# A decoder layer on one core: one timed list of steps, and normalising and masking on other engines

**Profiler page.** One profiled execution on the slowest core, in us unless ns is written; L12 is line 12 of the kernel. 1 busy time (PEld: TensorE's weight loads), 2 busy tenths in 40 slices (PEclk: granted clock), 3 DMA queues, 4 the chain that ended last, 5 costly groups with the idle time before them and its releaser, 6 DMA issues. The chain is left out here.

```text
span 1020.0 us, 16351 instructions
## 1 busy us (share of the span) xinstructions
PE 754.3 (74%) x4590; PEld 513.7 (50%) x4590; DVE 690.5 (68%) x3925; ACT 471.4 (46%) x922; POOL 312.7 (31%) x302
## 2 busy tenths in 40 slices
PE   3077394168888887398888878299888888869897
PEld 2013232134566455274666446175566556658786
DVE  4071499548995899168985879258994899598300
ACT  2006163126634764147633754146734674555453
POOL 5000113102242426033332416124242415434443
PEclk8559577567998999598988879798988999899999
DMA  4536202520010005500010003500001001100000
GB/s 99 58 35 255 23 3 47 64 33 8 1 15 10 7 22 59 63 2 12 1 19 7 8 24 42 67 13 13 1 3 22 7 2 14 12 6 1 0 6 6
DMA packets 31525, 27.79 MB, mean 27 GB/s; under 512 B 2196, under 2 KB 30792, under 8 KB 31048
## 3 DMA queue, kind: packets, MB, share of 16 engines
q1 hardware_dynamic: 31431, 26.71, 16.7%
HBM read 10.59 MB, written 1.05 MB: 11 GB/s over the span
## 5 line engine op out<-in xcount | busy, mean ns | idle before, releaser
L1060 DVE TENSOR_REDUCE nmax<-bank 128x1 f32<-128x512 f32 x256 | 166.1, 684 | 168.6 <-PE bank L623 167.8
L992 POOL TENSOR_TENSOR hh<-xe_mem 128x512 f32<-128x512 f32 x128 | 163.0, 1275 | 351.1 <-ACT xe_mem L768 345.9
L623 PE MATMUL bank<-KS,QS 96*128 96x512 bf16 x256 | 113.1, 477 | 95.4 <-DMA QS<-kq_p 90.8
L1115 DVE MATCH_REPLACE8 Sc<-top_next,Sc 128x77 f32<-128x77 f32 x768 | 160.8, 221 | 0.0
L768 ACT ACTIVATE xe_mem<-bank 128x512 f32<-128x512 f32 x128 | 76.3, 596 | 154.9 <-PE bank L747 154.7
L753 PE MATMUL bank<-hh,w_sb 128*128 128x256 f32 x512 | 139.6, 397 | 10.6 <-POOL hh L992 10.6
L747 PE MATMUL bank<-x2T,w_sb 128*128 128x256 f32 x512 | 141.9, 402 | 4.7 <-issue 3.3
L747 PE MATMUL bank<-xeT,w_sb 128*128 128x256 f32 x512 | 137.3, 392 | 0.0
L814 ACT ACTIVATE pool_mem<-bank 128x512 f32<-128x512 f32 x192 | 105.9, 624 | 28.7 <-PE bank L639 20.3
L753 PEld LDWEIGHTS bank<-hh,w_sb 128*128 128x128 f32 x512 | 99.0, 199 | 34.7 <-POOL hh L992 15.9
L1120 DVE MAX8 top_next<-Sc 128x8 f32<-128x77 f32 x768 | 116.1, 223 | 0.0
(11 more groups left out here) (129 smaller groups left out, 960.4 us busy)
## 6 DMA issues: line engine op xcount, KB each, us to landing
w_sb<-in_w SPq DMA_DIRECT2D x3, 2048.0 KB, 13.5
KS<-kq_p SPq DMA_DIRECT2D x36, 128.0 KB
QS<-kq_p SPq DMA_DIRECT2D x36, 128.0 KB
pool_mem<-qc_p SPq DMA_DIRECT2D x72, 64.0 KB
pool_mem<-in_x SPq DMA_DIRECT2D x4, 256.0 KB, 3.0
pool_mem<-in_pe SPq DMA_DIRECT2D x4, 256.0 KB, 3.3
xu<-in_x SPq DMA_DIRECT2D x8, 128.0 KB, 11.7
out<-yT SPq DMA_DIRECT2D x8, 128.0 KB, 1.8
```

The source lines that it names most:

```text
L623: mm(bank_in_turn(place, name, x, i)[:, :], QS[0:KR, head(g, j), q0:q0 + P], KS[0:KR, head(g, j), :], start=True, stop=True).then_inc(s["s ...
L992: tt(hh[:, i % 2, :], sg[:, i % 2, :], h3s[:, i % 2, :], ALU.mult).then_inc(s["hidden_done"], 1)
L1060: v.tensor_reduce(nmax[:, g, j, t:t + 1], ring[place % RING][:, :], AX.X, ALU.max, negate=True).then_inc(s["maxed"], 1)
L1115: v.match_replace(tile, top, tile, TAKEN).then_inc(s["select_step"], 1)
```

**Starting point.**

| | before |
|---|---|
| timed runs | 1030.24 us (1028.14 to 1032.11) |
| the profiled execution: span of its instructions | 1020.0 us (no time of its own is recorded) |
| mean granted TensorE clock | 0.851 |
| TensorE busy (PE) | 754.3 us, 74% |
| VectorE busy (DVE) | 690.5 us, 68% |
| ScalarE busy (ACT) | 471.4 us, 46% |
| GpSimd busy (POOL) | 312.7 us, 31% |
| instructions | 16351 |

**Computes.**

```python
# self-attention, post-norm
q, k, v = heads(x + pe)                        # three 128x128 projections with bias
out = softmax(q @ k.T / sqrt(8)) @ v           # per head, 512 x 512
h   = out @ wo + bo + (x + pe)
x   = layernorm(x + layernorm(h) * gamma + beta)
# cross-attention to the 77 context rows, the 32 largest scores of each row alone
s   = (Q @ K.T) / sqrt(8);  w = softmax(top_k(s, 32))
x   = layernorm(x + (w @ V_selected) @ Wo.T + bo)
# mixture of experts, two of eight for each token, computed densely
comb = top-2 gate of softmax(x @ wg), renormalised
out  = sum_e comb[:, e] * ((silu(x @ w1[e]) * (x @ w3[e])) @ w2[e])
x    = layernorm(x + out)
```

**Patch.** The loop goes: one list of 8 units is laid out in Python by times in microseconds, sorted by these times, and every engine walks it unrolled. Units 0 and 1 start at 0 and 22, later ones every 92 from 100 on, and the experts of each unit have a stretch of their own. Steps are finer, so that the parts of one step on different engines can stand at different places. An expert's scaled input is made one expert at a time into two buffers (before: all eight at once), with all of it on GpSimd (before: half on ScalarE). Normalising goes to ScalarE as a scale and a shift, the shift and the epsilon to GpSimd; the mask is marked by ScalarE and multiplied in by GpSimd; the splitting of the maxima (now into two parts, not three) and the gate's arithmetic go to GpSimd. Exponentials, cross queries and cross weights no longer share all of their memory, several small tiles have more buffers, and the cross-attention of unit 0 accumulates in the experts' bank.

```diff
-def run(eng, walk):
-    walk(prologue(), None)
-    with eng.Fori(2, B) as b:
-        walk(body(b), body(b, 1))
-    walk(epilogue(), body(B - 1))
+LEAD = 100
+SLOT = 92
+START = (0, 22) + tuple(LEAD + SLOT * n for n in range(NU - 2))
+END = LEAD + SLOT * (NU - 2)
...
+FFN = ((171, 265), (268, 326), (331, 418), (423, 510), (515, 602), (607, 690), (696, END + 84), (END + 94, END + 150))
...
+def plan():
+    steps = []
+    def put(t, name, u, i=0):
+        steps.append((t, len(steps), name, u, i))
...
+    def experts(g):
+        t0, t1 = FFN[g]
+        places = spread(t0, t1, [1] * (TILES[g] + 3), tensor_free)
+        for e in range(E):
+            t = places[per_expert(g) * e] - 4
+            for dt, name in ((0, "xsc"), (2.4, "xturn"), (3.2, "xet")):
+                put(t + dt, name, g, e)
+        for n in range(TILES[g]):
+            for dt, name in ((0, "w1"), (0.7, "silu"), (0.9, "w3"), (1.6, "h3"), (2, "hid")):
+                put(places[n] + dt, name, g, n)
...
+    return [step[2:] for step in sorted(steps)]
...
 # normalising: VectorE before, ScalarE after
-                for t in range(T):
-                    last = v.tensor_scalar(dst[:, t, :], hres[:, t, :], mv[:, t, 0:1], rstd[:, t:t + 1], ALU.subtract, ALU.mult)
+                for t in range(T):
+                    last = copy(dst[:, t, :], hres[:, ln, t, :], scale=rstd[:, ln, t:t + 1], bias=shift[:, ln, t:t + 1])
...
 # root of the variance, GpSimd
-                tt(rstd[:, :], veps[:, :], neg_half[:, :], ALU.pow).then_inc(s[result], 1)
+                link(ts(veps[:, ln, :], mv[:, ln, :, 1], EPS, None, ALU.add))
+                link(tt(rstd[:, ln, :], veps[:, ln, :], neg_half[:, :], ALU.pow))
+                for t in range(T):
+                    last = ts(shift[:, ln, t:t + 1], mv[:, ln, t, 0:1], rstd[:, ln, t:t + 1], -1.0, ALU.mult, ALU.mult)
...
 # masking: VectorE before, ScalarE and GpSimd after
-                            v.scalar_tensor_tensor(Ec[:, rows, :].rearrange("p a b -> p (a b)"),
-                                                   Sc[:, x.par, rows, :].rearrange("p a b -> p (a b)"), TAKEN,
-                                                   Ec[:, rows, :].rearrange("p a b -> p (a b)"), ALU.is_equal,
-                                                   ALU.mult).then_inc(s["masked"], 1)
+                elif name == "taken":
+                    act.wait_ge(s["select_step"], 56 * nth(x, i, G))
...
+                    nc.scalar.activation(part, part, ACT.Relu, scale=2.0 / TAKEN, bias=minus_one[:, :]).then_inc(s["marked"], 1)
...
+                elif name == "mask":
...
+                    tt(Ec[:, rows, :], Ec[:, rows, :], Sc[:, x % 2, rows, :], ALU.mult).then_inc(s["masked"], 1)
...
 # scaling of the experts' inputs, GpSimd
+                elif name == "xsc":
...
+                    tt(xe[:, i % 2, 0:nt, :], x2[:, first:first + len(us), :, :].rearrange("p u t d -> p (u t) d"),
+                       comb[:, first:first + len(us), :, i].rearrange("p u t -> p (u t)").unsqueeze(2).to_broadcast([P, nt, P]),
+                       ALU.mult).then_inc(s["xe_done"], 1)
```

More of the change, by code:

```diff
@@ L51 @@
 KR = 96
-KM = KR + PARTS
+MP = 2
+KM = KR + MP
 SCALE = float(HD) ** -0.5
@@ L61 @@
 NET = 8
-NF = E * FC // 2
 NST = PARTS * PARTS
+LN1, LN2, LN3, LN4 = range(4)
+GROUPS = tuple((u,) for u in range(NU))
+GROUP_OF = [next(g for g, us in enumerate(GROUPS) if u in us) for u in range(NU)]
+TILES = [16 * len(us) for us in GROUPS]
+TILE0 = [sum(TILES[:g]) for g in range(len(GROUPS) + 1)]
 def head(g, j):
     return 8 * (g // 2) + 2 * j + g % 2
[L71 to L90, removed]
@@ L93, in at @@
[L93 to L115, removed]
-    steps = []
[L117 to L120, removed]
@@ L123, in named @@
[L123 to L147, removed]
@@ L148 @@
[L148 to L203, removed]
@@ L206, in schedule_rest @@
[L206 to L215, removed]
@@ L218, in prologue @@
[L218 to L227, removed]
@@ L230, in body @@
[L230 to L237, removed]
@@ L241 @@
[L241 to L264, removed]
-        spread(numbered(left, "select_value", 0, G), later(END_VALUE[0])),
-        spread(named(left, *JOINS), END_JOIN[0]),
-        spread(named(last, "first_value") + numbered(last, "first_max", 0, G), END_FIRST),
-        spread(numbered(last, "select", 0, 4 * G), END_SELECT[1]),
-        spread(numbered(last, "select_turn", 0, G), END_VALUE[1]),
-        spread(numbered(last, "select_value", 0, G), later(END_VALUE[1])),
-        spread(named(last, *JOINS), END_JOIN[1]))
-    return [step for place in sorted(beside) for step in beside[place]]
@@ L304, in banks_filled, with slot, nth, per_expert @@
-def banks_filled(name):
-    return RING_READ[name][0] if name in RING_READ else 0
-def ring_places(steps, start):
-    places = []
-    for name, x, i in steps:
-        places.append(start)
-        start += banks_filled(name)
-    return places, start
+def slot(u):
+    return u % 4
+def nth(u, i=0, per=1, inc=1):
+    return (u * per + i + 1) * inc
+def per_expert(g):
+    return TILES[g] // E
+LEAD = 100
+SLOT = 92
+START = (0, 22) + tuple(LEAD + SLOT * n for n in range(NU - 2))
+END = LEAD + SLOT * (NU - 2)
@@ new lines @@
+MAX_GAP = (0.7, 0.7) + (0.95,) * 6
+EXPS = (22, 52) + tuple(t + 24 for t in START[2:])
+EXP_GAP = (0.8, 0.8) + (0.95,) * 6
+VALUED = tuple(EXPS[u] + EXP_GAP[u] * MT + 3.8 for u in range(NU))
+SCORED = tuple(t + 47 for t in VALUED)
+CROSSED = (START[2] + 38,) + tuple(t + 12 for t in START[3:]) + (END + 6, END + 58)
+CROSS = tuple(max((SCORED[u], CROSSED[u - 1])[:u + 1]) for u in range(NU))
+JOINED = tuple(t + 6 for t in CROSSED)
+FFN = ((171, 265), (268, 326), (331, 418), (423, 510), (515, 602), (607, 690), (696, END + 84), (END + 94, END + 150))
@@ new lines, in within, with tensor_free, vector_free, spread @@
+def within(t, ramp, max_phase, value_phase, rest, end):
+    if t < LEAD or t >= END:
+        return ramp if t < LEAD else end
+    offset = (t - LEAD) % SLOT
+    return max_phase if offset < 25 else value_phase if offset < 60 else rest
+def tensor_free(t):
+    return within(t, 0.5, 0.5, 0.2, 0.55, 0.9)
+def vector_free(t):
+    return within(t, 1.0, 0.3, 0.9 if (t - LEAD) % SLOT > 31 else 0.3, 0.85, 1.0)
+def spread(t0, t1, costs, free):
+    grid = 0.25
+    share = [free(t0 + grid * n) * grid for n in range(int((t1 - t0) / grid))]
+    scale, places, work, n, passed = sum(share) / sum(costs), [], 0.0, 0, 0.0
+    for cost in costs:
+        while n < len(share) - 1 and passed + share[n] < work * scale:
+            passed += share[n]
+            n += 1
+        places.append(t0 + grid * n)
+        work += cost
+    return places + [t1]
@@ new lines, in plan, with prepare, self_attention, tail @@
+def plan():
+    steps = []
+    def put(t, name, u, i=0):
+        steps.append((t, len(steps), name, u, i))
+    def prepare(b, t, late):
+        for dt, name in ((0, "load"), (10, "xp"), (11.5, "pturn"), (12.5, "xpt"), (14, "pproj"), (15, "kqf"), (17, "kqrest"),
+                         (19, "kqmid"), (20, "kqlow"), (20.2, "ve"), (20.5, "kqmove"), (late, "xpb")):
+            put(t + dt, name, b)
+    def self_attention(u):
+        for i in range(MT):
+            t = START[u] + MAX_GAP[u] * i
+            put(t, "max", u, i)
+            put(t + 0.9, "vmax", u, i)
+            if i % HT == HT - 1:
+                for dt, name in ((1.5, "split"), (4.5, "mturn"), (5.5, "mrow"), (6, "mmove")):
+                    put(t + dt, name, u, i // HT)
+        for i in range(MT):
+            t = EXPS[u] + EXP_GAP[u] * i
+            put(t, "exp", u, i)
+            put(t + 0.6, "pexp", u, i)
+            if i % 4 == 3:
+                put(t + 3.8, "value", u, i // 4)
+    def tail(u):
+        v = VALUED[u]
+        for dt, name in ((0, "ot"), (1.2, "flip"), (3, "on"), (5, "back"), (6.5, "ont"), (8, "proj"), (10, "res"), (12.5, "rs1"),
+                         (14.5, "n1"), (16, "mid"), (20, "st2"), (22, "rs2"), (24, "n2"), (26, "turn"), (27, "x1t"), (28, "x1b"),
+                         (29, "query"), (30, "qf"), (32, "qrest"), (34, "qmid"), (35.5, "qlow"), (35.7, "qmove")):
+            put(v + (dt if u else 0.8 * dt), name, u)
+        q = v + (40 if u else 33)
+        for n in range(8):
+            put(q + 0.7 * n, "score", u, n)
+            put(q + 1 + 0.7 * n, "sc", u, n)
+        put(START[u] + 4, "xuload", u)
+        put(START[u] + 12, "xub", u)
+    def cross(u):
+        put(JOINED[u - 1] if u else CROSS[u] - 4, "vcu", u)
+        works = [("first", g) for g in range(2)] + [("select", r) for r in range(4)]
+        for g in range(1, G):
+            works += [("select", 4 * g)] + ([("first", g + 1)] if g + 1 < G else [])
+            works += [("select", 4 * g + r) for r in range(1, 4)]
+        cost = [1.2 if name == "first" else 1.7 if i % 4 == 3 else 2.8 for name, i in works]
+        places = spread(CROSS[u], CROSSED[u], cost, vector_free)
```

(205 more changed lines are left out.)

1063 lines of the change are left out of this document (452 added, 611 removed).

**Outcome.** Run time went up by 2.8%.

The changed kernel takes 1056.47 us (median of 4 runs, 1049.74 to 1062.01) against 1030.87 for the kernel before: a ratio of 1.0277, interval [1.0202, 1.0351]. It is 26 us slower, where 125 us less had been forecast. The profiled execution took 1057.26 us, its span 1055.5.

What follows compares the result with a forecast made beforehand. The prediction took TensorE to set the time, busy 754.32 of 1020 us. Gains of 35 (stacked-query waits), 15 (normalisation waits), 60 (other idle time) and 15 (clock) sum to 125 us, so 1030 becomes 905, between 850 and 965.

Steps and rivals of the forecast that it cites:

- the main sum: Whole kernel: 35 + 15 + 60 us of TensorE's idle time and 15 for the clock, 125 us, so 1030 becomes 905.
- TensorE sets the time; the change can win its idle time.: Whole kernel: TensorE, busy 754.32 of 1020 us, keeps its multiplications; its 266 idle us and a higher clock can be won.
- Three waits for the stacked keys and queries, 53.3 us, lose 35.: TensorE's waits for stacked queries, 90.8 us: the longest, 37.5, stays; of the other three's 53.3 us, 35 go.
- Normalising on ScalarE gives back 15 us of 30.1.: TensorE's waits for a normalisation behind VectorE's selection rounds, 30.1 us: half, 15, goes with normalising on ScalarE and VectorE relieved.
- Starting unit 1 beside unit 0, and the experts earlier, fills 60 us.: TensorE's remaining idle time, 145 us: overlapping units 0 and 1 and starting experts earlier should fill some 60.
- The two stretches that were named: The first 255 us and stretches like 612 to 663, 22 us idle: said to hold most of the remaining idle time.
- the 145: TensorE's remaining idle time in us, apart from the waits for stacked queries and for a normalisation.
- A higher clock gives 15.: TensorE where half empty (clock 0.64 between 153 and 204 us, 0.83 between 612 and 663): higher granted clock, about 15 us.
- The way to the other side, 1040 us: GpSimd's fixed order: short links wait behind 1.2 us multiplications, the order no longer fits, 1040 us; chance of slower 0.06.
- the loss that it priced, 120 us: In the slower case, each unit's chain grows by 15 us, so eight units lose 120 us.
- a misfit without a price: In the slower case, the order no longer fits and the rest of the gain goes; no separate size given.

**Why the prediction was wrong.**

The kernel became slower mainly because the new order mixes Silu with Exp on ScalarE. Table loads went from 18 to 50, and without them, with Identity for Silu, the changed kernel took 1024.8 us in place of 1056.5, 0.9956 of the kernel before. The same edit in the kernel before changed nothing (0.9979). So the loads cost as much as the whole slowdown of 2.8%. The prediction did not count these loads at all: it priced what the change moves between engines, and not what the order does to the state of one of them.

The Trainium skill says so: "ScalarE: Activation LUTs", under "Table sets: the hidden batching unit", has its reader batch activations by table set. The runs agree, with a reservation. Taking away 20 of the 50 loads by reordering brought nothing measurable (1053.8 us), while leaving Silu out of only the seven expert tiles that stood among self-attention's exponentials, and so 14 loads, took off 17 us in the median and 15.5 in the trace. Where a load stands counted for more than how many there are.

The loads explain the sign, but only 32 of the 151 us between 905 and 1056. Without them the changed kernel still took 1024.8 us, 120 more than forecast. The step that failed there is the main sum: it let 110 us of TensorE's idle time go (35 + 15 + 60) and added 15 for a higher clock. In that run without loads TensorE was idle for 270.6 us, in the kernel before for 266, and the mean granted clock was 0.840, against 0.851. Where one wait went, others came.

Point by point:

- "TensorE sets the time; the change can win its idle time." TensorE stays the busiest engine (771 of 1055.5 us). But its idle time rose from 266 to 285 us.
- *Three waits for the stacked keys and queries, 53.3 us, lose 35.* They did not. All four together rose from 90.8 to 105.5 us, since for batch 1 (units 2 and 3) TensorE now waits 39.4 us, before 17.3, with nothing in its list ahead of them. Its work had been done earlier, while the transfers still took 41 us from the first issue at 145 us to the landing at 186, as long as before (167 to 208).
- *Normalising on ScalarE gives back 15 us of 30.1.* The wait itself fell to 2.6 us, more than forecast, but the time did not follow. New waits came, 31.9 us for scaled inputs and 23.5 for masked weights, and with masking, normalising and half the scaling put back on their old engines the kernel took 1059.2 us, the same. With the table loads in place, the relief of VectorE was worth nothing that can be measured: the middle three fifths of TensorE's work took 552 us before and 550 after, with VectorE busy for 416 and 340 us in it. With the loads out of both kernels they took 550 and 533; how much of these 18 us is VectorE's relief and how much the new order is not shown.
- *Starting unit 1 beside unit 0, and the experts earlier, fills 60 us.* This is the term that failed most, and it was drawn from too small a stock. TensorE was idle for 121 us in the first 255, but 54.8 of them are waits for stacked keys and queries and 15.6 waits for normalised rows, both already in the sum; and 17.4 of the 22 us between 612 and 663 are such a wait as well. The two stretches that were named held some 55 us of the 145. Then TensorE was 30 us ahead at a tenth of its work and 17 behind at a fifth, as unit 0's selection stood behind unit 2's maxima in VectorE's list, and these wait for the transfers; the experts started at 281 us, not before 264. With all from unit 2 on moved later in the list, that first fifth took 269 us instead of 292, and the kernel 10 us less (1046.6); there TensorE waited 26.6 us for the cross queries instead, and 14 us came back later.
- *A higher clock gives 15.* The mean granted clock fell from 0.851 to 0.831. In the last fifth it was 0.89 against 0.96 and TensorE busy 171 us against 161 for the same work; without table loads it was 0.92 and 163.
- The way to the other side, 1040 us, named GpSimd's queue. The direction and nearly the size came true, but by luck: with 77 us taken off GpSimd the time stayed, and the loss that it priced, 120 us, only leads back to 1025; the 15 up to 1040 were put down to a misfit without a price. Its chance of 0.06 was too low for a list of planned times that no row of the kernel before bears out: it starts unit 2 two planned microseconds before the transfers that the unit needs are issued.

What stays open: why the list without loads is no faster than the kernel before, for all that it moves, is shown only by stages. With the loads out of both kernels, 12 us are lost at the start, 18 won in the middle and 5 lost at the end, each from one trace. The start and the loads seem to be separate costs in part: with the later list and the reordering of the loads together the kernel took 1036.6 us, still 1.0124 of the kernel before. The later list without table loads was not run; it is the run that could show a gain. Why 18 loads cost the kernel before nothing is not shown either. It fits that behind 8 of 17 of them ScalarE had 0.5 to 4.9 us more to wait before its next activation, and in the changed kernel behind only 9 of 49.

**What to carry to other kernels.**

Before an order of work is finely interleaved, count the table loads that it makes: walk ScalarE's list and count the changes between functions of different tables, above all in stretches where ScalarE is what empties TensorE's banks. Do not book another engine's relief as gain without a stage in which that engine's wait ends last. And in a fixed list, look for work that stands behind a step that waits for a transfer: starting something earlier only moves the wait if nothing is left to fill it.

**What the runs showed of the hardware.**

- A table load took 1283 ns in every kernel, and where the activation behind it had nothing to wait for, it started at once: load at 734.29 us for 1.28 us, Silu at 735.58. The Trainium skill, "ScalarE: Activation LUTs", under "What ACT_TABLE_LOAD costs", gives the same 1283 ns and a drain of 1380 ns beside it; the trace shows the first and, here, no such gap.
- An engine that is busy for 52% of the span can still hold up the others: 49 loads, 63 us of ScalarE, cost 30, and half of that went with the 14 loads that stood in the stretches of some 30 us in which ScalarE empties the banks of self-attention's scores.
- In or right behind TensorE's waits of 5 to 7 us that ended at 895.1, 937.5 and 1000.6 us, the granted clock fell to the lower of its two levels, 1.2 GHz, for 7 to 10 us each. Over the last fifth of the work as a whole the mean clock was 0.89 and TensorE busy for 171 us, against 0.96 and 161 in the kernel before.
